# Reordering a gated cross-attention and mixture-of-experts kernel around one tensor queue

## Chip, cores and metric
The kernel runs on 8 cores of one Trainium2 chip, each with its own 2 of the 16 batches; the cores exchange nothing. The metric is the device time of one execution in microseconds, set by the slowest core. Three runs of the kernel before gave 37.22, 37.37 and 37.42 us, median 37.37.

## What is computed
x is (16, 128, 128): batch, token, feature. The context has the same shape. Cut to what matters:

```python
q = proj(layernorm(x), Wq, bq); v = proj(ctx, Wv, bv); k = proj(ctx, Wk, bk)   # 16 heads of 8
scores = where(mask == 0, -1e9, q @ v.T / sqrt(8))
attn = softmax(scores, -1) @ k
x = x + tanh(g_xattn) * (attn @ Wo.T + bo)               # called x1 below
h = layernorm(x)
s = sigmoid(h @ gate_weight.T)                           # 8 experts in 2 groups of 4
best group by the sum of its two best of s + gate_bias, then its top 2; weights s, normed, * 2.5
routed = sum_e w_e * relu(h @ up_e.T)**2 @ down_e.T      # 64 inner features an expert
shared = relu(h @ shared_up.T)**2 @ shared_down.T        # 256 inner features
x = x + tanh(g_ffn) * (routed + shared)
```

Both layernorms have no weights and an epsilon of 1e-5. Note that the keys' role in the scores is played by v.

## The kernel before
Every core holds two batches, j = 0 and 1. The program is written out by hand: each engine has its own list of calls, in program order, and semaphores tie them together. PSUM has eight banks of 512 float32 columns; `bank(j, b)` is one of the four of batch j. So most waits are either for data or for a bank to come free.

TensorE first runs seven matmuls on zeros. Then x is transposed (for bn_stats on VectorE), Wq is centred, and q is projected. `put_mask(j, g)` writes the mask into all four banks of a batch, and the scores are added to it, which is the *first pass*: `scores(j)`, 16 matmuls a batch in 32-row tiles (four quads g of 32 rows, four heads i each). Its only use is the maximum over the keys (`maxima`, VectorE, one a bank), which is put in spare rows of q. The *second pass* (`shifted_scores(j)`) computes the scores transposed and less their maximum; `exponentials(j, g)` on ScalarE turn each bank into probabilities. Then `denominators` (weights' sums, against ones) and `sum_over_keys` (against the keys), each four groups of four column tiles a batch.

`invert` and `divide` on VectorE give attnT. `residual(j)` and `project_out(j)` make two results of it: x1 in natural layout (tokens on partitions, two matmuls) and `ncT`, the negated centred transpose of x1 (two matmuls). The second layernorm is never applied to the data: `second_moments`, `second_mean`, `second_eps` (VectorE, L751 to L761) read x1's variance from the natural x1, and GpSimd turns it into rstd2 and gain (L307, L309). The router uses rstd2 as the scale inside `router_exp` (ScalarE, L389), and the feed-forward part multiplies its results by the gain.

`feed_up(j, n)` makes the 4 routed (n = 0) and 2 shared (n = 1) chunks of 128 inner features, ScalarE does Relu and Square (`positive`, `square`), and VectorE runs the router: from `denominators(j)` (L765) to `choose(j)` (L820), a chain of small dependent operations ending in `w_rep`, the weights repeated. `spread_weights(j)` transposes it, `weigh(j, n)` (VectorE, L833) multiplies half of the routed chunks, `shared_down` and `routed_down` project down, and `add_routed(j)` (L840) writes x2, which SP stores.

Inputs come by SP's queue in this order: xq (x transposed, Wq, small things), masks, cv (context, Wv, Wk), then a wait for cv, then ffn (Wo twice, gate, up weights) and down.

TensorE's order from the first pass on, with j in brackets: scores(0), project_keys, masks, scores(1), transpose_with_max(0), masks, second pass (0), transpose_with_max(1), masks, denominators and sum of quad 0 (0), second pass (1), centre_out_weights, the rest of denominators and sums (0), denominators (1), residual(0), one sum (1), project_out(0), the rest of the sums (1), and so on.

## Time and profile before

| quantity | value |
|---|---|
| median of 3 runs | 37.37 us |
| the profiled execution | 37.44 us |
| its span, slowest core (3) | 35.7 us |
| spans of the other cores | 34.8 to 35.5 us |
| TensorE busy | 30.3 us (85%) |
| TensorE weight loads | 21.9 us |
| VectorE busy | 20.7 us (58%) |
| ScalarE busy | 15.8 us (44%) |
| GpSimd busy | 9.6 us (27%) |
| chain that ended last | TensorE 76%, ScalarE 9%, issue 4%, VectorE 3% |

The span runs from the first to the last instruction of a core; the profiled execution's own time has 1.74 us more around it. Busy times are of core 3. The chain is followed back from the last instruction to whatever released it. A float32 matmul leaves two records, so a count of x64 is 32 matmuls. Matmuls are pipelined: the start of the next one, not the end of one, tells its price.

### The profile page before, as it was taken

What the parts mean: (1) busy time and instruction counts of PE and PEld (TensorE: products, weight loads), DVE (VectorE), ACT (ScalarE), POOL (GpSimd) and SP (SyncE); (2) the same over time, 40 slices, a digit from 0 to 9 for tenths busy, and PEclk for the clock granted to TensorE, in tenths of its full rate; (3) what the DMA queues carried; (4) which work ended last, traced back from release to release, by engine and by line L of the source; (5) the groups of instructions that cost most, each with busy time, mean ns of one, the idle gap of its engine ahead of it and who ended that gap; (6) DMA issues with size and microseconds to landing.
All of it is one profiled execution on the core that took longest, in us unless ns stands there. A gap on an engine that the chain in (4) does not pass through costs nothing.

```text
span 35.7 us, 909 instructions; the slowest of 8 cores (34.8 to 35.7 us)
## 1 busy us (share of the span) xinstructions
PE 30.3 (85%) x344; PEld 21.9 (61%) x344; DVE 20.7 (58%) x71; ACT 15.8 (44%) x41; POOL 9.6 (27%) x30
## 2 busy tenths in 40 slices
PE   0899999994998999999999999999999935889100
PEld 0333789370981773753758996679999915669000
DVE  0830077648369959937102697553599899865300
ACT  1951132019914009379519910050769899440000
POOL 3830905880006000000000810027018224306100
PEclk9999999999999999999999999999999999999999
DMA  0089902078962000000000000000000000000220
GB/s 0 2 204 220 156 5 92 0 144 294 360 217 86 0 18 0 0 0 0 0 0 0 0 18 0 0 0 0 0 0 9 0 0 0 0 0 18 73 67 6
DMA packets 1012, 1.78 MB, mean 50 GB/s; under 512 B 112, under 2 KB 624, under 8 KB 1008
## 3 DMA queue, kind: packets, MB, share of 16 engines
q1 hardware_dynamic: 1008, 1.72, 18.5%
q8 instruction: 3, 0.05, 0.6%
q14 instruction: 1, 0.01, 0.1%
HBM read 1.59 MB, written 0.13 MB: 48 GB/s over the span
## 4 chain that ended last, share of the span: by engine, by line
PE 76%; ACT 9%; issue 4%; DVE 3%; DVEq 0%
PE ps L540 11%; PE ps L444 9%; PE ps L517 8%; PE ps L581 7%; PE ps L498 6%; PE ps L484 5%; PE ps L602 3%; PE ps L594 3%; PE ps L459 3%; ACT relu L394 2%; PE ps L565 2%; PE ps L466 2%; PE ps L510 2%; PE ps L571 2%; PE ps L532 2%
## 5 line engine op out<-in xcount | busy, mean ns | idle before, releaser
L731 DVE TENSOR_REDUCE q_sb<-ps 128x4 f32<-128x512 f32 x8 | 5.0, 682 | 1.3 <-PE ps L498 1.3
L375 ACT ACTIVATE probsT<-ps 128x512 f32<-128x512 f32 x8 | 4.1, 602 | 2.0 <-PE ps L517 2.0
L444 PE MATMUL ps<-warm 128*128 128x512 bf16 x7 | 3.2, 630 | 1.0 <-DVE warm L843 1.0
L581 PE MATMUL ps<-ncT,ffn_sb 128*128 128x128 f32 x24 | 3.5, 282 | 0.0
L602 PE MATMUL ps<-down_sb,act_w 128*128 128x128 f32 x16 | 2.5, 290 | 1.1 <-DVE act_w L833 0.9
L303 POOL TENSOR_SCALAR x_biased<-xq_sb,out_bias 128x256 f32<-128x256 f32 x1 | 0.9, 932 | 8.4 <-DVE out_bias L737 8.4
L581 PEld LDWEIGHTS ps<-ncT,ffn_sb 128*128 128x128 f32 x24 | 3.0, 193 | 0.0
L602 PEld LDWEIGHTS ps<-down_sb,act_w 128*128 128x128 f32 x16 | 2.0, 190 | 1.4 <-DVE act_w L833 1.4
L484 PE MATMUL ps<-mask_add,ident 128*128 128x512 bf16 x8 | 2.6, 438 | 0.1
L540 PE MATMUL ps<-probsT,keys 128*32 128x128 f32 x64 | 2.5, 276 | 0.0
L307 POOL TENSOR_TENSOR rstd<-var_eps,power 128x1 f32<-128x1 f32 x2 | 1.1, 560 | 4.9 <-DVE var_eps L761 4.9
L444 PEld LDWEIGHTS ps<-warm 128*128 128x128 bf16 x7 | 0.9, 140 | 2.4 <-issue 1.4
L540 PE MATMUL ps<-probsT,ones 128*32 128x128 f32 x64 | 2.3, 276 | 0.0
L394 ACT ACTIVATE relu<-ps 128x256 f32<-128x256 f32 (+1 forms) x4 | 2.0, 488 | 0.7 <-PE ps L581 0.6
L744 DVE RECIPROCAL inv_den<-ps 128x128 f32<-128x128 f32 x2 | 1.9, 958 | 0.5 <-PE ps L540 0.5
L692 DVE BATCH_NORM_STATS2 stat<-ps 128x6 f32<-128x128 f32 x2 | 0.6, 299 | 2.7 <-PE ps L448 2.7
L400 ACT ACTIVATE act<-relu 128x256 f32<-128x256 f32 (+1 forms) x4 | 2.1, 520 | 0.1
L361 ACT ACTIVATE q_top<-ps,xq_sb 128x128 f32<-128x128 f32 x4 | 1.1, 368 | 2.2 <-PE ps L479 2.2
L517 PE MATMUL ps<-q_top,vA 32*128 32x256 f32 x16 | 1.9, 426 | 0.1
L540 PEld LDWEIGHTS ps<-probsT,ones 128*32 128x32 f32 x64 | 1.6, 109 | 0.5 <-issue 0.4
L498 PE MATMUL ps<-vA,q_first 32*128 32x128 f32 x32 | 1.5, 296 | 0.5 <-ACT vA L346 0.5
L498 PEld LDWEIGHTS ps<-vA,q_first 32*128 32x128 f32 x32 | 1.1, 185 | 1.2 <-ACT vA L346 0.9
(108 smaller groups left out, 64.3 us busy)
## 6 DMA issues: line engine op xcount, KB each, us to landing
ffn_sb<-ffn_w SPq DMA_DIRECT2D x1, 576.0 KB, 4.2
down_sb<-down_w SPq DMA_DIRECT2D x1, 384.0 KB, 5.0
cv_sb<-cv_w SPq DMA_DIRECT2D x1, 256.0 KB, 4.7
xq_sb<-xq_w SPq DMA_DIRECT2D x1, 208.0 KB, 2.7
mask_in<-masks SPq DMA_DIRECT2D x1, 128.0 KB, 2.4
out<-x SPq DMA_DIRECT2D x2, 64.0 KB, 1.6
```

The costliest lines, as they stand in the source:

```text
L375: act_e.activation(probsT[:, j, g, :, :].rearrange("p i q -> p (i q)"), bank(j, g), ACT.Exp).then_inc(s_probs, 1)
L394: act_e.activation(relu[:, j, a:b, :].rearrange("p c t -> p (c t)"), up_ps(j, a, b), ACT.Relu, scale=-1.0)\
L400: act_e.activation(act[:, j, a:b, :].rearrange("p c t -> p (c t)"), relu[:, j, a:b, :].rearrange("p c t -> p (c t)"), ACT.Square).then_inc ...
L444: pe.matmul(bank(1, 3), warm[:, :], warm[:, :].unsqueeze(1).to_broadcast([P, IN_GROUP, P]), start=True, stop=True)
L484: pe.matmul(bank(j, g), ident16[:, :], mask_add[:, j, :].unsqueeze(1).to_broadcast([P, IN_GROUP, P]), start=True, stop=False)
L498: last = pe.matmul(bank(j, g, i * P, P), q_first[rows, j, i, :], v[rows, j, :], start=False, stop=(i == IN_GROUP - 1), tile_position=(g * ...
L517: done = pe.matmul(bank(j, g, n * PAIR * P, PAIR * P), (vA, vB)[n][rows, j, :], q_top[rows, j, n * PAIR:(n + 1) * PAIR, :], start=(n == 0 ...
L540: done = pe.matmul(ps[i * QUAD:(i + 1) * QUAD, place:place + P], of(g, i), probsT[:, j, g, i, :], start=first, stop=last, tile_position=(0 ...
L581: last = pe.matmul(up_ps(j, c, c + 1), ffn_c("up")[:, c * P:(c + 1) * P], ncT[:, j, :], start=True, stop=True)
L602: last = pe.matmul(routed_ps(j), act_w[:, j, c, :], down_sb[:, c * P:(c + 1) * P], start=(c == 0), stop=(c == ROUTED_CHUNKS - 1))
L731: dve.tensor_reduce(tops, bank(j, g).rearrange("p (n i k) -> p n i k", n=2, k=P), AX.X, ALU.max).then_inc(s_max, 1)
L744: dve.reciprocal(inv_den[:, j, :], bank(j, 1, 0, P)).then_inc(s_inv, 1)
```

## The change
It does five things at once.

1. Inputs: Wk leaves the cv transfer and goes with Wo, gate and the small router inputs into a transfer `out_w` of its own, issued directly behind cv; the up weights are a transfer behind the wait for cv.
2. Front: x of batch 1 is transposed ahead of the query bias; q of batch 0 is transposed once, after two masks instead of four; VectorE makes all four copies of q for the first pass, ScalarE none. Keys and centred output weights are projected after both first passes, and ScalarE scales the output weights.
3. Second pass: batch 0 goes quads 0, 1, 3, 2, with quad 2 last (its bank holds the output weights until then); batch 1's second pass follows at once, ahead of all denominators and sums.
4. x1: `project_out` makes only ncT. `deviations` squares it on ScalarE from PSUM, `variance` is a matmul of the squares against a column of 1/128, `second_eps` adds epsilon on ScalarE. The natural x1 is made later by `project_uncentred`, copied at the end of ScalarE's list.
5. Router and weighing: GpSimd takes batch 1's first router step, the norm of batch 0 and its reciprocal (as a power), and the weighing of batch 0's second half, from a copy of the weights that ScalarE makes; VectorE runs the two routers one after the other and then weighs the other three halves. Several semaphores become one a batch.

```diff
+QUAD_ORDER = ((0, 1, 3, 2), (0, 1, 2, 3))
...
-CV_COLS, CV_WIDTH = columns((("ctx", LOCAL * P), ("wv", P), ("wk", P)))
-FFN_COLS, FFN_WIDTH = columns((("wo_n", P), ("wo", P), ("gate", EXPERTS), ("gate_b", EXPERTS),
-                               ("before", EXPERTS * EXPERTS), ("pad", 48), ("up", FEATURES)))
-
-
-def build(nc, xq_w, cv_w, masks, ffn_w, down_w, out):
+CV_COLS, CV_WIDTH = columns((("ctx", LOCAL * P), ("wv", P)))
+OUT_COLS, OUT_WIDTH = columns((("wk", P), ("wo_n", P), ("wo", P), ("gate", EXPERTS), ("gate_b", EXPERTS),
+                               ("before", EXPERTS * EXPERTS), ("pad", 48)))
...
+        def ncT_ps(j):
+            return bank(j, 2, 0, P)
 
         def x1_ps(j):
-            return bank(j, 2, 0, P)
-
-        def ncT_ps(j):
-            return bank(j, 3, 0, P)
+            return bank(j, 2, P, P)
+
+        def var_ps(j):
+            return bank(j, 0, 2 * P, 1)
...
             sp.dma_start(cv_sb[:, :], cv_w[:, :]).then_inc(s_cv, 16)
+            sp.dma_start(out_sb[:, :], out_w[:, :]).then_inc(s_wo, 16)
             sp.wait_ge(s_cv, 16)
-            sp.dma_start(ffn_sb[:, :], ffn_w[:, :]).then_inc(s_ffn, 16)
+            sp.dma_start(up_sb[:, :], up_w[:, :]).then_inc(s_up_in, 16)
             sp.dma_start(down_sb[:, :], down_w[:, :]).then_inc(s_down, 16)
...
+            def denominators(j):
+                pool.wait_ge(s_rexp, j + 1)
+                pool.tensor_scalar(r_den[:, j, :], r_exp[:, j, :], 1.0, None, ALU.add).then_inc(s_router[j], 1)
...
+            def weigh(j, n):
+                a, b = n * HALF_CHUNKS, (n + 1) * HALF_CHUNKS
+                pool.wait_ge(s_act[j][0], 1)
+                pool.wait_ge(s_weights, 1)
+                pool.tensor_tensor(act_w[:, j, a:b, :], weights[:, :].unsqueeze(1).to_broadcast([P, HALF_CHUNKS, P]),
+                                   act[:, j, a:b, :], ALU.mult).then_inc(s_act_w[j], 1)
...
+            second_deviation(0)
+            gains(0)
+            second_deviation(1)
+            denominators(1)
+            gains(1)
             norm(0)
+            invert_norm(0)
+            weigh(0, 1)
             routed_gain(0)
             add_shared(0)
-            norm(1)
-            routed_gain(1)
             add_shared(1)
...
+            def deviations(j):
+                act_e.wait_ge(s_ncT_ps, j + 1)
+                act_e.activation(squares[:, j, :], ncT_ps(j), ACT.Square).then_inc(s_sq, 1)
+
+            def second_eps(j):
+                act_e.wait_ge(s_var, j + 1)
+                act_e.wait_ge(s_consts, 2)
+                act_e.activation(var_eps2[:, j:j + 1], var_ps(j), ACT.Identity, bias=eps[:, :]).then_inc(s_ve2, 1)
+
+            def keep_weights(j):
+                act_e.wait_ge(s_weights_ps, j + 1)
+                act_e.activation(weights[:, :], weights_ps(j), ACT.Copy).then_inc(s_weights, 1)
...
             query_weights()
             query_bias()
-            queries_last()
             values(0)
             values(1)
             copy_keys(0)
             copy_keys(1)
             queries_with_max(0)
-            for g in range(GROUPS):
-                exponentials(0, g)
-            for g in range(GROUPS):
-                exponentials(1, g)
+            out_weights()
+            for j in range(LOCAL):
+                for g in QUAD_ORDER[j]:
+                    exponentials(j, g)
+            deviations(0)
             centred(0)
-            keep_x1(0)
+            second_eps(0)
             router_exp(0)
-            positive(0, 1)
-            square(0, 1)
+            deviations(1)
             centred(1)
             positive(0, 0)
+            second_eps(1)
+            square(0, 0)
+            positive(0, 1)
             router_exp(1)
-            square(0, 0)
+            square(0, 1)
             positive(1, 0)
+            keep_weights(0)
             square(1, 0)
-            gate_shared(0)
             positive(1, 1)
             square(1, 1)
+            keep_x1(0)
+            gate_shared(0)
             keep_x1(1)
             gate_shared(1)
...
+            def shifted_scores_0():
+
+                put_mask_shifted(0, 1)
+                pe.wait_ge(s_keys, LOCAL)
+                put_mask_shifted(0, 0)
+                pe.wait_ge(s_q_top[0][0], 1)
+                shifted_pair(0, 0, 0, False, False)
+                shifted_pair(0, 0, 1, False, False)
+                pe.wait_ge(s_q_top[0][1], 1)
+                shifted_pair(0, 0, 3, True, False)
+                shifted_pair(0, 1, 0, False, True)
+                shifted_pair(0, 1, 1, False, True)
+                shifted_pair(0, 1, 3, False, False)
+                mask_last(0)
+                transpose_with_max(1)
+                pe.wait_ge(s_wo_nc, 1)
+                put_mask_shifted(0, 2)
+                shifted_pair(0, 0, 2, False, False)
+                shifted_pair(0, 1, 2, False, True)
...
             def residual(j):
-                pe.wait_ge(s_probs, GROUPS * (j + 1))
+                pe.wait_ge(s_probs, GROUPS * j + QUAD_ORDER[j].index(2) + 1)
                 pe.wait_ge(s_x_biased, 1)
-                pe.wait_ge(s_wo_nc, 1)
-                mine = x_biased[:, j * P:(j + 1) * P]
-                pe.matmul(x1_ps(j), mine, ident[:, :], start=True, stop=False)
-                pe.matmul(ncT_ps(j), neg_centre[:, :], mine, start=True, stop=False)
+                pe.matmul(ncT_ps(j), neg_centre[:, :], x_biased[:, j * P:(j + 1) * P], start=True, stop=False)
 
             def project_out(j):
                 pe.wait_ge(s_attnT, j + 1)
+                pe.matmul(ncT_ps(j), wo_nc[:, :], attnT[:, j, :], start=False, stop=True).then_inc(s_ncT_ps, 1)
+
+            def variance(j):
+                pe.wait_ge(s_sq, j + 1)
+                pe.wait_ge(s_consts, 2)
+                pe.matmul(var_ps(j), squares[:, j, :], per_feature[:, :], start=True, stop=True).then_inc(s_var, 1)
+
+            def project_uncentred(j):
+                pe.wait_ge(s_ncT, j + 1)
                 pe.wait_ge(s_wo_scaled, 1)
+                pe.matmul(x1_ps(j), x_biased[:, j * P:(j + 1) * P], ident[:, :], start=True, stop=False)
                 pe.matmul(x1_ps(j), attnT[:, j, :], wo_scaled[:, :], start=False, stop=True).then_inc(s_x1_ps, 1)
...
             transpose_x(0)
             centre_query_weights()
+            transpose_x(1)
             query_bias()
-            transpose_x(1)
             project_queries(0)
             project_queries(1)
             pe.wait_ge(s_ident16, 1)
             put_mask(0, 1)
             pe.wait_ge(s_bq, 1)
             put_mask(0, 2)
-            pe.wait_ge(s_stat, 1)
-            put_mask(0, 0)
-            pe.wait_ge(s_stat, 2)
-            put_mask(0, 3)
             transpose_queries(0)
             pe.wait_ge(s_cv, 16)
             project_values()
             transpose_queries(1)
+            pe.wait_ge(s_stat, LOCAL)
+            put_mask(0, 0)
+            put_mask(0, 3)
             scores(0)
-            project_keys()
+            put_mask(1, 1)
             put_mask(1, 2)
+            pe.wait_ge(s_q_first[1][1], 1)
+            put_mask(1, 3)
             pe.wait_ge(s_vB, LOCAL)
             put_mask(1, 0)
-            pe.wait_ge(s_keys, LOCAL)
-            put_mask(1, 1)
-            pe.wait_ge(s_q_first[1][1], 1)
-            put_mask(1, 3)
             scores(1)
+            project_keys()
+            centre_out_weights()
             transpose_with_max(0)
-            for g in range(GROUPS - 1):
-                put_mask_shifted(0, g)
-            shifted_scores(0)
-            mask_last(0)
-            transpose_with_max(1)
+            shifted_scores_0()
             for g in range(GROUPS - 1):
                 put_mask_shifted(1, g)
+            shifted_scores_1()
             pe.wait_ge(s_ones, 1)
-            denominators(0, 0)
-            sum_over_keys(0, 0)
-            shifted_scores(1)
-            mask_last(1)
-            centre_out_weights()
-            denominators(0, 1)
-            denominators(0, 2)
-            denominators(0, 3)
-            sum_over_keys(0, 1)
-            sum_over_keys(0, 2)
-            sum_over_keys(0, 3)
+            for g in QUAD_ORDER[0]:
+                denominators(0, g)
+            for g in QUAD_ORDER[0]:
+                sum_over_keys(0, g)
+            residual(0)
             denominators(1, 0)
             denominators(1, 1)
+            project_out(0)
             denominators(1, 2)
             denominators(1, 3)
-            residual(0)
+            residual(1)
             sum_over_keys(1, 0)
-            project_out(0)
+            variance(0)
+            gate_logits(0)
             sum_over_keys(1, 1)
             sum_over_keys(1, 2)
             sum_over_keys(1, 3)
-            residual(1)
-            gate_logits(0)
+            feed_up(0, 0, (0, 2))
+            project_out(1)
+            feed_up(0, 0, (1, 2))
+            variance(1)
+            gate_logits(1)
             feed_up(0, 1)
-            project_out(1)
-            feed_up(0, 0)
+            project_uncentred(0)
+            feed_up(1, 0)
+            feed_up(1, 1)
+            spread_weights(0)
+            project_uncentred(1)
             pe.wait_ge(s_down, 16)
             shared_down(0)
-            gate_logits(1)
-            feed_up(1, 0)
-            spread_weights(0)
-            feed_up(1, 1)
-            routed_down(0, 0)
             shared_down(1)
             spread_weights(1)
+            routed_down(0, 0)
             routed_down(0, 1)
             routed_down(1, 0)
             routed_down(1, 1)
...
+            def weigh_first():
+                dve.wait_ge(s_act[0][0], 1)
+                dve.wait_ge(s_weights, 1)
+                dve.tensor_tensor(act_w[:, 0, 0:HALF_CHUNKS, :], weights[:, :].unsqueeze(1).to_broadcast([P, HALF_CHUNKS, P]),
+                                  act[:, 0, 0:HALF_CHUNKS, :], ALU.mult).then_inc(s_act_w[0], 1)
...
             first_queries(0, 0)
+            first_queries(0, 1)
             first_queries(1, 0)
             first_queries(1, 1)
             for j in range(LOCAL):
                 for g in range(GROUPS):
                     maxima(j, g)
             queries_with_max(1)
-            out_weights()
-            invert(0)
-            divide(0)
-            invert(1)
-            second_moments(0)
-            second_mean(0)
-            second_eps(0)
-            divide(1)
+            for j in range(LOCAL):
+                invert(j)
+                divide(j)
             dve.wait_ge(s_lowest, 1)
             denominators(0)
-            score(0)
-            bias_choices(0)
-            second_moments(1)
-            best_of_groups(0)
-            second_mean(1)
-            add_best(0)
-            second_eps(1)
-            better_group(0)
-            compare(0)
-            break_ties(0)
-            rank(0)
-            choose(0)
-            denominators(1)
-            score(1)
-            bias_choices(1)
-            invert_norm(0)
-            best_of_groups(1)
-            add_best(1)
-            better_group(1)
-            weigh(0, 0)
-            compare(1)
-            break_ties(1)
-            rank(1)
-            choose(1)
-            weigh(0, 1)
+            for j in range(LOCAL):
+                score(j)
+                bias_choices(j)
+                best_of_groups(j)
+                add_best(j)
+                better_group(j)
+                compare(j)
+                break_ties(j)
+                rank(j)
+                choose(j)
+            weigh_first()
             weigh(1, 0)
             weigh(1, 1)
+            norm(1)
             invert_norm(1)
             add_routed(0)
+            routed_gain(1)
             add_routed(1)
```

## Rows read from the trace of the kernel before

**Rows 1.** Cores: span and mean granted clock of TensorE.
```profile
core 0: 34.8 us, clock 1.000
...
core 3: 35.7 us, clock 1.000
```

**Rows 2.** Chain that ended last, core 3: start us, us, what.
```profile
8.95 1.17 PE ps L498 x32
...
14.10 1.64 PE ps L517 x16
...
17.50 1.07 PE ps L517 x16
...
19.34 2.32 PE ps L540 x80
...
25.85 0.89 PE ps L581 x8
...
31.56 0.44 DVE act_w L833
...
32.04 1.17 PE ps L602 x8
...
33.34 0.35 DVE x L840
```

**Rows 3.** TensorE in order of time, core 3: start us, us, instruction.
```profile
6.23 1.44 PE L484 MATMUL ps<-mask_add,ident 128*128 128x512 bf16 x4
7.50 0.27 PE L471 MATMUL ps<-ident,q_sb 128*128 128x128 f32 x1
...
12.94 0.44 PE L479 MATMUL ps<-ident,q_sb 128*128 128x128 f32 x2
```

**Rows 4.** VectorE in order of time, core 3.
```profile
7.92 1.30 DVE L714 TENSOR_TENSOR q_first<-ps,xq_sb 128x256 f32<-128x256 f32 x3 [0.49 <-PE ps L473]
...
13.03 2.48 DVE L731 TENSOR_REDUCE q_sb<-ps 128x4 f32<-128x512 f32 x4 [0.40 <-PE ps L498]
...
27.98 0.17 DVE L765 TENSOR_SCALAR r_den<-r_exp 128x8 f32<-128x8 f32 x1
...
29.36 0.42 DVE L833 TENSOR_TENSOR act_w<-ps,act 128x256 f32<-128x256 f32 x1
...
29.96 0.21 DVE L810 TENSOR_TENSOR r_beats<-r_eq,ffn_sb 128x64 f32<-128x64 f32 x1
...
30.53 0.29 DVE L820 SCALAR_TENSOR_TENSOR w_rep<-r_rank,r_score 128x128 f32<-128x128 f32 x1
```

**Rows 5.** ScalarE in order of time, core 3.
```profile
15.36 2.07 ACT L375 ACTIVATE probsT<-ps 128x512 f32<-128x512 f32 x4 [0.80 <-PE ps L517]
18.59 2.06 ACT L375 ACTIVATE probsT<-ps 128x512 f32<-128x512 f32 x4 [1.17 <-PE ps L517]
23.34 0.28 ACT L379 ACTIVATE ncT<-ps 128x128 f32<-128x128 f32 x1 [2.68 <-PE ps L572]
...
27.41 0.27 ACT L389 ACTIVATE r_exp<-ps,rstd 128x8 f32<-128x8 f32 x1
```

**Rows 6.** GpSimd in order of time, core 3.
```profile
19.75 0.93 POOL L303 TENSOR_SCALAR x_biased<-xq_sb,out_bias 128x256 f32<-128x256 f32 x1 [8.43 <-DVE out_bias L737]
...
26.64 0.55 POOL L307 TENSOR_TENSOR rstd<-var_eps,power 128x1 f32<-128x1 f32 x1 [1.72 <-DVE var_eps L761]
...
29.95 0.55 POOL L324 TENSOR_TENSOR x_shared<-shared,x 128x128 f32<-128x128 f32 x1 [0.93 <-ACT shared L406]
...
32.71 0.45 POOL L324 TENSOR_TENSOR x_shared<-shared,x 128x128 f32<-128x128 f32 x1
```

**Rows 7.** Transfers: KB, us from issue to landing.
```profile
cv_sb<-cv_w SPq DMA_DIRECT2D x1, 256.0 KB, 4.7
```

**Rows 8.** Costliest groups: busy us, mean ns, idle before.
```profile
L744 DVE RECIPROCAL inv_den<-ps 128x128 f32<-128x128 f32 x2 | 1.9, 958 | 0.5 <-PE ps L540 0.5
```

219 lines of the change are left out of this document (115 added, 104 removed).

## Prediction

> **What bounds the kernel now.** I read the spans of the cores first, then the chain of waits of the slowest one, then each engine's instructions in order of time, then the transfers. The cores end within 0.9 us of one another and none shows a lowered mean clock [rows 1]; all my sums are for core 3, the slowest. The profiled execution took 37.44 us, 0.07 above the median of 37.37; the span is 35.7, so 1.74 us lie around it, and I keep those fixed. The last write of x2 ends at 33.34 + 0.35 = 33.69, and what follows it (store and wait) takes 2.0 us and doesn't change.
>
> The chain [rows 2] is mostly TensorE's own queue, in program order. The prices in it: a 128x128 float32 matmul 0.89 / 4 = 0.22 us (each has two records); a group of four column tiles of weights or sums 2.32 / 10 = 0.23 us; a whole second pass 1.07 us; a first pass 1.1. TensorE is thus the bound between 8.9 and 28 us, and the question for each edit is which work stands ahead of the one that others wait for. The clearest case is batch 0: ScalarE finishes its exponentials at 15.36 + 2.07 = 17.43 [rows 5], yet its centred transpose reaches ScalarE only at 23.34 [rows 5], because batch 1's second pass, and then all of batch 1's denominators, are issued before the projection. After 28 us the bound is VectorE: router of batch 1, weighing, then eight chunks of routed matmuls and the last write [rows 2, 4].
>
> **Front, to the first pass.** Before, four mask matmuls stand between the projections and the transpose of q: 6.23 to 7.50 [rows 3]. Now two do (estimate 0.43 each at this early pace, between 1.27 / 4 = 0.32 and 1.44 / 2 = 0.72 by those rows), one of the two transposes is gone, and x1's transpose comes one matmul earlier. The transposed q is then ready at about 7.4, not 7.9 (VectorE took it at 7.92 [rows 4]). ScalarE no longer copies half of it ahead of the values; VectorE does, 0.43 more there, beside ScalarE's values. Values are projected at 7.2 and ScalarE has the first by 8.3: the first pass starts at 8.3 instead of 8.95, 0.63 earlier. It ends 1.17 later, at 9.5; batch 0's maxima take 2.48 and batch 1's 2.48 directly behind [rows 4], since keys are no longer projected between the passes (0.55 less for TensorE) and the scores of batch 1 are there at 11.4. Maxima end at 14.5 instead of 15.51.
>
> The keys and the output weights now come behind both first passes: two plus one and a half matmuls, 11.4 to 12.25, in which TensorE would have waited for maximum four of batch 0 (12.0) anyway. Cost on the path 0.25. The transposes with maxima start at 12.25 against 12.94 [rows 3]: 0.69 ahead. wk, wo and the gate now come in a transfer of their own of 256 KB, issued directly behind cv. cv itself shrinks from 256 to 192 KB; it landed 4.7 us after its issue at 1.7 [rows 7], so at 6.4, and is wanted at 7.2. SP's queue holds one issue more (0.4) ahead of its wait for cv, which ends later than that anyway; the up and down weights behind it are wanted after 22.
>
> **Second pass.** Batch 0's pass began at 14.10 [rows 2], so now at 13.4; without quad 2 it is through at 14.8 (1.64 less one matmul). Behind it stand the last mask, batch 1's transposes and quad 2's mask, 0.22 each, and then quad 2's two matmuls, one after the other on the same row tile. Beside others these cost nothing extra; alone, a 256-column one is twice 0.22, so 0.86 for both (bounds 0.53, were they to overlap like a round of the pass, and 1.07). Batch 0's part ends at 16.3, and most of the 0.69 is given back. A new wait, for wo_nc, stands in TensorE's queue ahead of quad 2, with all of batch 1 behind it; wo_nc is there at 14.25, a microsecond before. But the weights and sums of quad 0, 0.57, no longer stand between the passes. Batch 1's masks (0.65) and its pass put the first of its exponentials at 18.06, against 18.59 [rows 5]. The two output-weight operations move from VectorE to ScalarE, in front of batch 0's exponentials: 13.8 to 14.25, hidden, since the first shifted scores are there at 14.6. If that cover goes they cost 0.45. x_biased, 0.93 on GpSimd [rows 6], moves to 14 from 19.75: hidden in both.
>
> **Weights, sums, projection.** TensorE is free at 18.2. Eight groups of batch 0 (1.8), one residual matmul and two groups of batch 1: 20.64. VectorE's reciprocal, 0.96 [rows 8], and the division are done by 20.55. The projection is one matmul instead of two, its transpose is in PSUM at 21.05, and ScalarE takes it at 21.08, against 23.34: 2.26 earlier. This is the largest step, and it is order, not less work.
>
> **Variance.** The old chain is bn_stats, bn_aggr and add on VectorE; the new one is Square on ScalarE (0.28, the price of the copy [rows 5]), a one-column matmul with its latency (0.3) and one small ScalarE operation (0.25; neither is in this trace, bounds for each 0.2 and 0.6). For batch 0 r_exp is written near 23.3. For batch 1: sums end 22.64, half of the up projection fits until 23.08 while VectorE divides, projection at 23.18, transpose at ScalarE 23.62. Then square, copy, Relu of batch 0, variance's last step, Square, half a Relu come first in ScalarE's queue, and r_exp of batch 1 stands seventh: 25.6 instead of 27.41 [rows 5], 1.8 ahead. Its rstd2 (GpSimd 0.55 [rows 6]) is ready at 25.4. The natural x1 (two matmuls of 0.22 and a copy a batch) has moved into TensorE's spare time behind the up projections and to the end of ScalarE's queue.
>
> **Router and end.** Batch 1's chain ran from 27.98 to 30.53 + 0.29 = 30.82, 2.84, with one weighing of 0.42 inside it that delayed it by an estimated 0.2 [rows 4]. Now its first step is on GpSimd (about the same 0.2 and two handoffs), nothing stands inside it, and it ends at 25.87 + 0.35 + 2.44, near 28.65. VectorE's weighing of batch 0's first half is queued behind the whole router, 28.6 to 29.0. GpSimd weighs the other half, 128x256 of two inputs: no such row; 0.45 is the 128x128 one and 0.93 the 128x256 with one input [rows 6]; I take 0.85, from 27.65 to 28.5, covered by 0.5 us. Behind it on GpSimd stand the routed gain and both additions of x1, done at 29.8, and wanted at 30.2. Then TensorE: eight matmuls of batch 0 from 29.05 to 29.95; batch 1's weighings end at 29.9 meanwhile; its eight take 1.17 [rows 2] with the last latency, ending 31.1; last write 31.15 to 31.5. That is 2.2 before 33.69. Sum: 37.44 - 2.2 = 35.25, and with small handoffs that I surely missed 35.3.
>
> **Which rule speaks against it.** When GpSimd added 128x128 at 29.95, VectorE's two-input 128x64 operation of 29.96 kept its 0.21, and the GpSimd one took 0.55 instead of the 0.45 of the one at 32.71 [rows 4, 6]. Something is shared, and the one that came second paid a little. The Trainium skill, "SBUF — State Buffer", in what it says of the shared port pair (the glossary row and the points on contention), has it that a VectorE operation with two SBUF inputs and a GpSimd operation that reads SBUF exclude each other for a whole instruction, whichever starts second waiting. The trace agrees in sign, 0.10 us, but no wait of a whole instruction is in it.
>
> **Rivals.** (1) The two engines shut each other out: GpSimd's 0.85 from 27.65 falls on batch 1's router (its two-input comparisons lie near 27.6 to 28.4). If VectorE is second, its chain stands until 28.5 and w_rep comes 0.65 later; all behind it too: 35.3 + 0.65 = 35.95. For it: 0.55 against 0.45. Against: the router's chain around that row kept its pace. That is also the result that the page named above would give.
> (2) The output weights' transfer crowds cv. The trace has no transfer in flight beside cv's end. If cv lands at 7.8 and not by 7.2, all shifts by 0.6: 35.9. For it: nothing is held back any more. Against: cv is ahead in the same queue and smaller.
> (3) The order is looser than I have it: TensorE runs ahead, and more of ScalarE's queue is idle. ScalarE lets r_exp(1) be as early as 25.0, and the quad 2 matmuls cost only 0.5: 34.8.
> (4) Slower: TensorE's granted clock falls to 1.2 GHz for lack of work in the new wait for maxima or q_top near 13 us, and stays there. Every matmul above would double; once over 2.2 us of the queue between 13 and 25 runs at that level the gain is gone, and with half of it (6 us) the time is 41. The granted clock was 1.000 throughout although TensorE idles there before as well [rows 1]; the new pauses are no longer than the old.
> (5) No change: had the bound been the transfers or ScalarE's total the order would not matter, 37.4. The chain speaks against it.
>
> **How the numbers follow.** Chances: forecast 0.50, (1) 0.22, (2) 0.08, (3) 0.11, (4) 0.05, (5) 0.04. The likeliest gives 35.3, with its own range 34.9 to 35.7. (1) to (3) reach from 34.8 to 35.95; with the bounds of the unpriced steps (quad 2 0.4, variance 0.4 each way) I take 34.7 to 36.3, which leaves (4), (5) and tails out. Half a per cent is 0.19 us, about what can be told from no change: faster 0.91, same 0.04, slower 0.05.
>
> **What the new profile would show.** First pass at 8.3 on the slowest core; maxima of both batches back to back, 5 us; exponentials of batch 1 at about 18.1; transpose of batch 0 copied near 21.1; r_exp of batch 1 near 25.6; GpSimd's weighing at 0.7 to 0.95 us; last write ending at 31.5. Wrong would be: two-input VectorE operations of 0.5 us or more beside that weighing (rival 1); the values' projection waiting for cv (2); a granted clock under 1 (4); or quad 2 costing more than a microsecond, so that exponentials of batch 1 stay at 18.6.

## The result: 4% slower, and the profile after

The changed kernel took 39.04 us (median of 6 runs, 38.81 to 39.60) against 37.39 us for the kernel before on the same chip (6 runs, 37.22 to 37.43): ratio 1.044, 95% interval 1.040 to 1.048. The prediction was 35.3 us and faster, so it missed its direction, and by 3.7 us. Ratios here leave out executions in which one half of the chip ran slower than the other at a lower clock, and executions over 1.5% slower than the kernel's fastest.

The cores of the changed kernel, as in [rows 1]:

```profile
core 0: 36.5 us, clock 0.991
...
core 3: 36.6 us, clock 0.998
```

The profiled execution took 39.17 us, so 2.57 us lie around the span where 1.74 lay before. The chain that ended last, core 3, as in [rows 2] (start us, us, what):

```profile
1.70 5.27 DMA cv_sb<-cv_w
...
8.26 1.17 PE ps L554 x32
...
13.53 1.64 PE ps L566 x12
15.17 0.32 PE ps L572
...
15.93 1.06 PE ps L566 x4
...
17.74 1.08 PE ps L566 x16
...
19.14 1.88 PE ps L611 x64
21.02 0.42 PE ps L634 x2
21.44 0.57 PE ps L611 x16
22.01 0.42 PE ps L638 x2
22.43 0.57 PE ps L611 x16
...
24.32 0.79 PE ps L611 x24
...
25.75 0.33 PE ps L638 x2
...
32.03 2.07 PE ps L687 x16
...
34.22 0.35 DVE x L916
```

Read it from the top. The first pass starts at 8.26, as forecast. Batch 0's second pass without quad 2 (x12) takes 1.64 us, the same as all 16 records took in [rows 2]; then quad 2 alone (x4) takes 1.06 us, as much as batch 1's whole pass (1.08). And each 128x128 matmul that stands between groups of column tiles (L634, L638) takes 0.42 us, and the two groups behind it 0.57 where 0.46 is the pace of the row of 64.

ScalarE, as in [rows 5]: batch 0's four copies of q_top, batch 1's exponentials, ncT of batch 0, and both r_exp.

```profile
12.85 1.14 ACT L388 ACTIVATE q_top<-ps,xq_sb 128x128 f32<-128x128 f32 x4 [0.22 <-PE ps L535]
...
18.83 2.07 ACT L410 ACTIVATE probsT<-ps 128x512 f32<-128x512 f32 x4 [1.21 <-PE ps L566]
...
22.64 0.27 ACT L414 ACTIVATE ncT<-ps 128x128 f32<-128x128 f32 x1
...
25.07 0.27 ACT L437 ACTIVATE r_exp<-ps,rstd 128x8 f32<-128x8 f32 x1 [0.68 <-POOL rstd L317]
...
28.00 0.27 ACT L437 ACTIVATE r_exp<-ps,rstd 128x8 f32<-128x8 f32 x1
```

Batch 1's r_exp is at 28.00, later than the 27.41 of [rows 5], although everything up to the maxima came 0.69 us sooner. VectorE, as in [rows 4], and GpSimd, as in [rows 6]:

```profile
9.45 4.88 DVE L810 TENSOR_REDUCE q_sb<-ps 128x4 f32<-128x512 f32 x8 [0.83 <-PE ps L554]
...
29.94 0.22 DVE L862 TENSOR_TENSOR r_eq<-r_masked 128x64 f32<-128x64 f32 x1
30.08 0.75 DVE L863 TENSOR_TENSOR r_beats<-r_masked 128x64 f32<-128x64 f32 x1
...
31.34 0.29 DVE L879 SCALAR_TENSOR_TENSOR w_rep<-r_rank,r_score 128x128 f32<-128x128 f32 x1
```
```profile
29.96 0.79 POOL L346 TENSOR_TENSOR act_w<-weights,act 128x256 f32<-128x256 f32 x1
```

All eight maxima run back to back, as forecast. The second comparison of the router takes 0.75 us instead of 0.22 while GpSimd's weighing runs from 29.96 to 30.75.

**A ruler without the start's scatter.** From the start of the first maximum to the start of the last write of x2 took 23.20 us on all eight cores of the kernel before (33.34 - 10.14 on core 3), and 24.77 on all eight of the changed one (34.22 - 9.45), within 0.02. What scatters between cores lies ahead of it (or, in some runs below, in the last store or in the clock of single cores). So two numbers stand beside every run below: this stretch, and what lay around the spans. The loss then has two parts: 1.57 us in the stretch, and 0.57 us around the spans (mean 2.29 against 1.72), of which an earlier start of the slowest core gave some back. The first maximum came at 9.2 to 10.1 before (median of the cores 9.27) and at 9.0 to 9.5 after (9.18): only the late cores gained much.

### The profile page after: what moved, and what is told of

Same layout as the page of the kernel before. It is cut to its first block, busy times and chain, and to the rows that moved or that the text cites. A ratio compares the mean times of both kernels' runs of the same rounds, so it can differ in the third digit from the quotient of the medians.

```text
span 36.5 us, 928 instructions; the slowest of 8 cores (36.2 to 36.6 us)
## 1 busy us (share of the span) xinstructions
PE 31.6 (87%) x347; PEld 22.1 (60%) x347; DVE 19.9 (55%) x63; ACT 16.5 (45%) x46; POOL 11.0 (30%) x34
## 2 busy tenths in 40 slices
DMA packets 1156, 1.77 MB, mean 49 GB/s; under 512 B 128, under 2 KB 768, under 8 KB 1152
## 3 DMA queue, kind: packets, MB, share of 16 engines
q1 hardware_dynamic: 1152, 1.72, 15.7%
## 4 chain that ended last, share of the span: by engine, by line
PE 80%; ACT 7%; DVE 3%; issue 2%; DVEq 0%
PE ps L611 11%; PE ps L566 10%; PE ps L496 9%; PE ps L664 7%; PE ps L554 6%; PE ps L687 6%; PE ps L540 4%; PE ps L560 3%; ACT act L448 3%; ACT relu L442 2%; PE ps L634 2%; PE ps L638 2%; PE ps L678 2%; PE ps L511 2%; PE ps L572 2%
## 5 line engine op out<-in xcount | busy, mean ns | idle before, releaser
L664 PE MATMUL ps<-ncT,up_sb 128*128 128x128 f32 x24 | 3.5, 283 | 0.0
L664 PEld LDWEIGHTS ps<-ncT,up_sb 128*128 128x128 f32 x24 | 3.0, 192 | 0.2 <-issue 0.2
L566 PE MATMUL ps<-q_top,vA 32*128 32x256 f32 x16 | 2.6, 426 | 0.3 <-ACT q_top L388 0.3
L566 PE MATMUL ps<-q_top,vB 32*128 32x256 f32 x16 | 2.3, 385 | 0.0
L566 PEld LDWEIGHTS ps<-q_top,vA 32*128 32x128 f32 x16 | 1.2, 182 | 1.7 <-ACT q_top L388 1.0
L442 ACT ACTIVATE relu<-ps 128x512 f32<-128x512 f32 (+1 forms) x4 | 1.9, 486 | 0.4 <-PE ps L664 0.4
L448 ACT ACTIVATE act<-relu 128x512 f32<-128x512 f32 (+1 forms) x4 | 2.1, 522 | 0.0
L678 PE MATMUL ps<-down_sb,act 128*128 128x128 f32 x8 | 1.3, 288 | 0.7 <-ACT act L448 0.7
```

Of the source, the lines that this page charges most:

```text
L442: act_e.activation(relu[:, j, a:b, :].rearrange("p c t -> p (c t)"), up_ps(j, a, b), ACT.Relu, scale=-1.0)\
L448: act_e.activation(act[:, j, a:b, :].rearrange("p c t -> p (c t)"), relu[:, j, a:b, :].rearrange("p c t -> p (c t)"), ACT.Square).then_inc ...
L566: done = pe.matmul(bank(j, g, n * PAIR * P, PAIR * P), (vA, vB)[n][rows, j, :], q_top[rows, j, n * PAIR:(n + 1) * PAIR, :], start=first, s ...
L664: last = pe.matmul(up_ps(j, c, c + 1), up_sb[:, c * P:(c + 1) * P], ncT[:, j, :], start=True, stop=True)
L678: last = pe.matmul(shared_ps(j), act[:, j, c, :], down_sb[:, c * P:(c + 1) * P], start=(c == ROUTED_CHUNKS), stop=(c == CHUNKS - 1))
```

## The experiments

The stretch is that of the profiled execution, on all cores unless the row says otherwise; the time around the spans is the mean of the executions that the ratio keeps.

| kernel | ratio to before, 95% interval | stretch us | around the spans us |
|---|---|---|---|
| before | 1 | 23.20 | 1.72 |
| changed | 1.044 [1.040, 1.048] | 24.77 | 2.29 |
| e1 before + transfers split | 1.002 [0.998, 1.006] | 23.20 | 1.81 |
| e8 before + 16 semaphores | 0.997 [0.993, 1.001] | 23.20 | 1.75 |
| e2 before + front | 0.991 [0.988, 0.995] | 23.20 | 2.06 |
| e10 before + variance by squares | 1.029 [1.024, 1.035] | 24.10 | 1.82 |
| e12 e2 + sizes sorted | 0.985 [0.981, 0.989] | 22.87 | 2.04 |
| e3 changed, weighing on VectorE | 1.033 [1.028, 1.037] | 24.40 | 2.13 |
| e4 changed, quad 2 in place | 1.005 [1.001, 1.009] | 23.76 | 1.79 |
| e9 e4, quad 0 between the passes | 1.002 [0.999, 1.005] | 23.68 | 1.79 |
| e5 changed, sizes sorted | 1.035 [1.029, 1.041] | 24.13 (24.44 on 3 cores) | 2.50 |
| e13 e3 + e4 | 1.004 [1.000, 1.007] | 23.39 | 1.83 |
| e7 e3 + e4 + e5 | 0.996 [0.991, 1.001] | 22.74 | 1.93 |
| e11 e7, one store | 1.003 [0.999, 1.007] | 22.74 | 1.74 |
| e16 changed, variance as before | 1.101 [1.094, 1.108] | 25.37 (26.47 and 26.96 on 2 cores) | 2.66 |
| e14 changed, warm-up in pieces | 1.026 [1.020, 1.031] | 24.77 | 1.82 |
| e15 e7, warm-up in pieces | 0.980 [0.972, 0.987] | 22.74 | 1.76 |
| e18 e15, variance as before | 1.031 [1.025, 1.037] | 23.14 (24.74 on 1 core) | 1.89 |

**e1, e8: inputs and semaphores.** The edit of e1 is point 1 of the change in the kernel before; that of e8 is the last line here.

```diff
+            sp.dma_start(ffn_sb[:, :], ffn_w[:, :]).then_inc(s_ffn, 16)
             sp.wait_ge(s_cv, 16)
-            sp.dma_start(ffn_sb[:, :], ffn_w[:, :]).then_inc(s_ffn, 16)
+            sp.dma_start(up_sb[:, :], up_w[:, :]).then_inc(s_up_in, 16)
...
+        s_unused = [sem(f"s_unused{n}") for n in range(16)]
```


> The kernel before with the change's transfers alone: Wk, Wo and gate in one transfer right behind cv, the up weights in another; six inputs instead of five. The changed kernel has about 2.6 us around its slowest span where the one before has 1.7. Theory (a sixth input tensor and its transfer cost time outside the spans): 37.8 to 38.2 us with spans as before. Rival (what lies around the spans comes from something else, such as the number of semaphores or the skew between cores): 37.4 us, no change.

> The kernel before with 16 semaphores more that nothing uses, to see what the 0.4 to 0.8 us more around the changed kernel's spans are. Theory (each semaphore costs some time before the first or after the last instruction): 37.5 to 37.9 us at unchanged spans of 34.8 to 35.7. Rival (it is something else): 37.35 us.

Neither moved the time. The sixth transfer and the extra semaphores are out, as causes of the 0.57 us around the spans too.

**e2: the front alone** (point 2 up to the first pass, in the kernel before).

```diff
-            queries_last()
...
             put_mask(0, 2)
-            pe.wait_ge(s_stat, 1)
-            put_mask(0, 0)
-            pe.wait_ge(s_stat, 2)
-            put_mask(0, 3)
             transpose_queries(0)
...
             transpose_queries(1)
+            pe.wait_ge(s_stat, LOCAL)
+            put_mask(0, 0)
+            put_mask(0, 3)
             scores(0)
...
             first_queries(0, 0)
+            first_queries(0, 1)
```


> The kernel before with the change's front alone: x1's transpose ahead of the query bias, two mask matmuls and one transpose less ahead of the transposed q, all four copies of q on VectorE. Theory (the front gain is real, 0.7 us at the first pass by the changed kernel's rows, and TensorE's queue hands it on undiminished): 36.7 to 37.0 us. Rival (it is used up before the end, for instance in VectorE's maxima, which start no earlier relative to the rest): 37.3 us.

0.9% faster (0.3 us), with the stretch unchanged. The slowest core's span fell by 0.7 us (means 35.65 and 34.93), much as forecast for core 3, but 0.34 us more lay around it. On the median core the first maximum came only 0.08 us sooner (9.27 to 9.19).

**e3: GpSimd's weighing back on VectorE** (in the changed kernel).

```diff
             invert_norm(0)
-            weigh(0, 1)
             routed_gain(0)
```


> The changed kernel with batch 0's second half weighed on VectorE, behind the first half, and not on GpSimd. Theory (GpSimd's 0.79 us instruction shut VectorE's two-input comparison out for 0.53 us, but TensorE's shared_down of batch 1 ended only 0.1 us before the weights): the comparison falls from 0.75 to 0.22 us and the time falls by 0.0 to 0.3 us, as the second weighing (0.34) now stands in VectorE's queue. Rival (the lock is worth its whole 0.5 us to the end): 38.5 us. Second rival (the 0.75 us isn't from GpSimd): the comparison stays at 0.75.

VectorE, core 3:

```profile
29.81 0.22 DVE L862 TENSOR_TENSOR r_beats<-r_masked 128x64 f32<-128x64 f32 x1
```

The comparison is back at 0.22, and the stretch is 0.37 shorter although VectorE now does one weighing of 0.42 more. So moving that half to GpSimd cost more than it saved, and my expectation (0 to 0.3 us) was a little low.

**e4: quad 2 in place**, and the output weights projected behind both second passes, scaled on VectorE, as before.

```diff
-QUAD_ORDER = ((0, 1, 3, 2), (0, 1, 2, 3))
+QUAD_ORDER = ((0, 1, 2, 3), (0, 1, 2, 3))
...
                 mask_last(0)
                 transpose_with_max(1)
-                pe.wait_ge(s_wo_nc, 1)
-                put_mask_shifted(0, 2)
-                shifted_pair(0, 0, 2, False, False)
-                shifted_pair(0, 1, 2, False, True)
```


> The changed kernel with quad 2 of batch 0 back among the others, and the output weights projected behind both second passes and scaled on VectorE, as before. Theory (two matmuls alone on a row tile cost 1.06 us of TensorE's queue, a whole pass, and one more mask and one more switch of tile size 0.3; the output weights cost 0.5 in their new place): batch 1's exponentials start 0.9 to 1.4 us earlier, and the time falls by 0.5 to 0.9 us. Rival (TensorE's queue before the projections has slack and the end hangs on ScalarE's and VectorE's chain): under 0.2 us.

Its chain, core 7:

```profile
13.25 1.64 PE ps L557 x16
14.89 0.32 PE ps L563
...
16.08 1.32 PE ps L557 x15
```

The pass with quad 2 in it takes the same 1.64 us as without. The stretch is 1.01 us shorter. The edit moves the output weights too, so this is the sum of both; the turn of 1.06 us that quad 2 had alone is gone from TensorE's queue and accounts for it. So quad 2's second turn was paid for in full. This is the largest single term. The time fell by more, from ratio 1.044 to 1.005, as 0.50 us less lay around the spans; I had expected 0.5 to 0.9 us in all.

Why the pass did not get shorter without quad 2 stands in the code and in the trace. Ahead of quad 3 TensorE waits for the second half of q_top (`s_q_top[0][1]`). In the changed kernel ScalarE finishes it at 12.85 + 1.14 = 13.99, and quad 3's first record is at 14.04, 0.51 behind the start of the pass. From quad 3's first record to the next instruction it is 1.06 us in every pass that I can compare: batch 0 before and after, batch 1 after, and both in e4, whose batch 1 waits 0.27 for VectorE's half and takes 1.32 in all. Quad 2 alone takes 1.06 too. So a quad costs 1.06 us alone or beside the others, and the rest of the 1.64, some 0.5 us, goes with the wait for ScalarE, which is there with three quads as with four.

**e9** puts quad 0's weights and sum back between the passes, in e4's kernel:

```diff
+            denominators(0, 0)
+            sum_over_keys(0, 0)
             for g in range(GROUPS - 1):
                 put_mask_shifted(1, g)
```


> The changed kernel with quad 2 in place (37.39 us) and, in addition, batch 0's quad 0 weights and sum put back between the two second passes, as before. Theory (the order of these is neutral, since all of it is TensorE work ahead of the projections, but one more round trip between tile sizes costs 0.2 to 0.3): batch 1's exponentials 0.5 to 0.6 us later, the time 0 to 0.3 us up. Rival (moving batch 1's second pass ahead was worth its 0.5 us): 37.9 us.

The stretch is 0.08 us shorter with it, and the time is the same. That batch 1's second pass goes ahead of that work, a main point of the change, is worth nothing.

**e5: TensorE's matmuls sorted by tile size** (in the changed kernel).

```diff
-            denominators(1, 0)
-            denominators(1, 1)
-            project_out(0)
-            denominators(1, 2)
-            denominators(1, 3)
-            residual(1)
-            sum_over_keys(1, 0)
+            residual(1)
+            project_out(0)
+            for g in range(GROUPS):
+                sum_over_keys(1, g)
             variance(0)
```
(All of batch 1's denominators go ahead of residual(0).)

> The changed kernel with TensorE's order between the sums of batch 0 and the up projection sorted by tile size: all of batch 1's denominators, then both residuals and batch 0's projection, then all of batch 1's sums, then variance and gate. Same instructions, two round trips between column tiles and whole-array matmuls instead of four. Theory (a round trip costs 0.3 us of TensorE's queue: 0.42 for the first whole-array matmul instead of 0.22, 0.12 more for the first group of tiles): batch 1's sums end 0.6 us earlier and the time falls by 0.3 to 0.6 us. Rival (the 0.42 is a wait for something else, such as the division or the residual's data, and moves along): no change or up to 0.3 slower, since batch 0's projection comes later.

Its chain, core 3:

```profile
18.71 2.76 PE ps L611 x96
21.47 0.64 PE ps L634 x4
22.11 0.22 PE ps L638 x2
22.33 1.01 PE ps L611 x32
23.34 0.33 PE ps L643 x2
23.67 0.02 issue
23.69 0.27 ACT var_eps L423
```

Now the second residual and the projection take 0.22 each, and from the first denominator to the last sum it is 4.63 us, against 5.97 before the sorting (19.14 to 25.11, with variance and gate 0.54 inside). The stretch falls by 0.64 on five cores and 0.33 on three: part goes into a new wait for var_eps, the last row.

**e12** sorts the kernel before in the same way, on top of e2:

```diff
             residual(0)
-            sum_over_keys(1, 0)
+            residual(1)
             project_out(0)
+            sum_over_keys(1, 0)
             sum_over_keys(1, 1)
             sum_over_keys(1, 2)
             sum_over_keys(1, 3)
-            residual(1)
```


> The kernel before with the changed front (37.02 us alone) and TensorE's residuals and batch 0's projection next to one another, one round trip between tile sizes less and batch 0's projection behind one sum less. Theory: spans 0.3 us under the front's, 36.6 to 36.8 us. Rival (the order of before had hidden it): 37.0 us.

0.33 us less stretch, spans of 34.1 to 34.7 us, time 36.77 us: 1.5% faster than before, with two small edits.

**e13, e7, e11: sums of these.** e13 has the edits of e3 and e4, e7 those of e3, e4 and e5, and e11 is e7 with one store:

```diff
             for j in range(LOCAL):
                 sp.wait_ge(s_x2[j], 1)
-                sp.dma_start(out[:, j, :], x2[:, j, :]).then_inc(s_out[j], 16)
+            sp.dma_start(out[:, :, :], x2[:, :, :]).then_inc(s_out[0], 16)
```


> The changed kernel with quad 2 in place and the weighing back on VectorE, TensorE's order left as changed. Theory (spans add up: 35.3 less 0.5): spans 34.8, 36.9 us or less. It also tells whether the late landings of the last stores depend on the order sorted by tile size: if they come from how early and how evenly the cores end, some are seen here too; if from that order, none.

> The changed kernel with three undone at once: quad 2 in place, the second half weighed on VectorE, and the order sorted by tile size. If they add up: 37.4 - 0.5 - 0.4 = 36.4 to 36.6 us, faster than both kernels. Rival (they lie on parallel paths, and ScalarE's chain of Relu and Square of batch 1 takes over): 36.9 to 37.2.

> The kernel with three undone, whose work ends at 32.2 us on all cores but whose last store landed up to 3.5 us after its issue on some cores (1.2 on others), with both batches' outputs stored by one transfer after the last write. Theory (the late landings come from two stores close together): spans 34.1 to 34.5 on all cores, 36.5 to 36.9 us. Rival (they come from eight cores writing at the same moment): spans up to 36.7 again, 37.5 us.

The terms add up to 0.02: 24.77 - 0.37 - 1.01 = 23.39 (e13), and sorting takes 0.65 more, 22.74 (e7). The times do not follow: e13 took 37.47 us, where I had expected 36.9 or less, and e7's time is no better than that of the kernel before. Its ten executions took 36.92 to 38.67 us, median 37.77, and the 0.996 rests on three of them, 36.92 to 37.36; I had expected 36.4 to 36.6. In the profiled one the spans are 34.1 to 34.3 us on four cores and 35.4 to 36.7 on the others, all with the last write at 31.8 to 32.0: on those the last store landed late. One store instead of two (e11), which I expected to cure it at 36.5 to 36.9 us, did not: 37.59 us (median of ten), and on core 0 it was 3.74 us from the start of the last write to the end of the span, where the others had 2.5 to 2.8.

**e10: variance by squares alone, in the kernel before.**

```diff
+            deviations(0)
             centred(0)
             keep_x1(0)
+            second_eps(0)
             router_exp(0)
...
             residual(1)
+            variance(0)
             gate_logits(0)
```
(The matmuls of `feed_up(j, 0)` wait for var_eps as well, as in the changed kernel.)

> The kernel before with the variance alone changed: squares of the centred transpose on ScalarE, a one-column matmul, epsilon on ScalarE, no bn_stats; the natural x1 is still made beside it and everything else keeps its order. Theory (from ncT in PSUM to r_exp the new way takes 1.9 us for batch 1 and 2.6 for batch 0, where the old one took 1.6 from x1 in PSUM and 1.6 to 1.9): r_exp(1) 0.3 to 0.6 us later and the time 0.2 to 0.5 us up, 37.5 to 37.8. Rival (VectorE's router of batch 0, freed of two interleaved statistics, is faster by as much): 37.3 us.

ScalarE, core 3:

```profile
22.57 0.28 ACT L389 ACTIVATE squares<-ps 128x128 f32<-128x128 f32 x1 [2.68 <-PE ps L591]
...
24.13 0.26 ACT L394 ACTIVATE var_eps<-ps,eps 128x1 f32<-128x1 f32 x1 [0.94 <-PE ps L596]
25.07 0.27 ACT L404 ACTIVATE r_exp<-ps,rstd 128x8 f32<-128x8 f32 x1 [0.68 <-POOL rstd L313]
```

From the transpose to r_exp it is 2.5 us here, and 1.62 before (23.34 to 24.96): the one-column matmul itself is short, but it stands in TensorE's queue behind three sums and a residual, which bn_stats on VectorE did not. It costs 0.9 us of stretch and 1.0 of time, where I had expected 0.2 to 0.5.

**e16, e18: variance as before, in the changed order.** The change's point 4 undone: both pairs of matmuls again, bn_stats, bn_aggr and add on VectorE.

```diff
+                pe.matmul(x1_ps(j), mine, ident[:, :], start=True, stop=False)
                 pe.matmul(ncT_ps(j), neg_centre[:, :], mine, start=True, stop=False)
...
-            variance(0)
             gate_logits(0)
```


> The changed kernel with x1's variance as before: bn_stats, bn_aggr and add on VectorE from the natural x1, which is projected beside the centred one again. Theory (squares cost): in the kernel before they alone cost 1.05 us, as the one-column matmul stands behind sums and a residual in TensorE's queue; undone here they give back as much but for the 0.2 us that TensorE then spends on the two natural matmuls ahead of the second projection: first maximum to last write from 24.8 to 24.0, time 38.2, ratio 1.022. Rival: the path through the changed kernel is TensorE's queue to batch 1's projection, which the natural matmuls lengthen by 0.9 in total, and nothing is won: 39.0, ratio 1.044.

> All four parts undone (quad 2 in place, weighing on VectorE, sizes sorted, variance from the natural x1), with the fifteen pieces: what is left of the change is its front, batch 1's second pass ahead of all weights and sums, and the routers one after the other. If the four costs add up: first maximum to last write 22.7 less 0.5 to 0.8, so 22.0; spans 33.5, time 35.3, ratio 0.946, which is the prediction's own figure. Rival (no more in it): the variance was hidden once the other three were gone: as the run with three undone and pieces, 36.0, ratio 0.965.

My expectations failed, and the rival of e16 was the nearer one. The stretch gets longer by 0.60 (e16) and by 0.40 with the other three parts gone (e18 against e15). My reading, which no run here separates further, is that in this order TensorE's queue is what counts, and that the natural x1's two matmuls a batch are better late. What is shown is that the squares are a gain here and a loss in the kernel before; the same edit has a price only together with its order.

e16 is far slower than its stretch says, since on two cores TensorE's clock fell. The page of core 5 (the granted clock in tenths), its chain, and its stretches (us, busy us of each engine, clock, DMA share, GB/s):

```profile
PEclk9999999999999999999999999999999998555899
```
```profile
32.22 3.65 PE ps L659 x16
```
```profile
30.00:31.00 1.00, 0.24 (x2) 0.24 (x3) 0.97 (x5) 0.97 (x4) 1.00 (x3) 1.00 0.00 0
...
32.00:33.00 1.00, 0.99 (x5) 0.80 (x6) 0.85 (x4) 0.00 (x0) 0.47 (x1) 0.70 0.00 0
33.00:34.00 1.00, 1.00 (x7) 1.00 (x6) 0.29 (x3) 0.00 (x0) 0.00 (x0) 0.50 0.00 0
```

At the lower level (0.50, 1.2 GHz) the sixteen last records take 3.65 us, and 2.07 on the chain of the changed kernel. TensorE was busy 0.24 of the microsecond from 30 to 31. Core 3 of the same execution was busy 0.06 of it and kept 1.00, so what decides is not in these rows.

e18's time holds the same fall. Its core 7, the slowest of the profiled execution (36.4 us), has a granted clock of 0.50 from 31 to 33 us, its last sixteen records take 3.65 us where core 6 needs 2.06, and its stretch is 24.74 instead of 23.14:

```profile
30.20 3.65 PE ps L651 x16
```

So of e16 and e18 only the stretches of the other cores tell what the variance costs, and not the ratios.

**e14, e15: the instruction packets.** The page counts the packets of the instruction queue q8 within the span (packets, MB, share), first before, then changed:

```profile
q8 instruction: 3, 0.05, 0.6%
```
```profile
q8 instruction: 2, 0.03, 0.4%
```

The third packet of q8 (16 KB) is not gone: the trace's transfers have it at 37.2 to 38.3 us on the cores of the changed kernel, behind spans of 36.2 to 36.6, and at 31.0 to 32.2 in the kernel before. It took 0.9 to 1.4 us. Before, it came when 336 or 337 of TensorE's 344 matmul records had begun, on every core, so it seems to follow TensorE's progress. That is not all of it: in e4 it came at 31.7 on three cores and at 32.4 to 36.6 on the others. e14 and e15 move it by lengthening TensorE's stream ahead of all work:

```diff
-            def keep_busy():
-                pe.matmul(bank(1, 3), warm[:, :], warm[:, :].unsqueeze(1).to_broadcast([P, IN_GROUP, P]),
-                          start=True, stop=True)
+            def keep_busy(pieces):
+                width = BANK // pieces
+                for n in range(pieces):
+                    pe.matmul(bank(1, 3, n * width, width), warm[:, :],
+                              warm[:, :].unsqueeze(1).to_broadcast([P, width // P, P]), start=True, stop=True)
...
-                keep_busy()
+                keep_busy(1 if n < 2 else IN_GROUP)
```


> The changed kernel with five of its seven warm-up matmuls each in four pieces of 128 columns, fifteen more instructions in TensorE's stream and no more work. Theory (code): the 0.57 us by which the time exceeds the span more than before comes from a 16 KB instruction packet that TensorE's stream fetches after the span's end (at 37.2 to 38.3 us, spans 36.2 to 36.6); with the stream longer the fetch falls inside the span, near 31 us, and what lies around the span goes from 2.29 back to 1.8; spans as before at 36.4, time 38.5, ratio 1.030. Rival: the packet is a bystander, 2.3 stays around the span and the time is 39.0, ratio 1.044.

> The kernel with three parts undone (quad 2 in place, weighing on VectorE, sizes sorted), and the same fifteen pieces. Theory (code): there the 16 KB packet came at 32.6 to 33.0 on the cores whose last store landed up to 3.5 us late, and behind the end on the others; moved to near 30 us it disturbs no store: all cores' spans 34.2, 1.8 around them, time 36.0, ratio 0.965. Rival: stores land late for another reason, spans from 34.2 to 36.7 as they were, time 37.1 to 37.8, ratio 0.995.

In e14 the packet came at 29.3 to 33.7, the stretch stayed at 24.77, and 1.82 us lay around the spans instead of 2.29, as expected; the time fell from 39.0 to 38.25 us, the ratio from 1.044 to 1.026. In e15 it came at 28.1 to 31.3, ahead of the stores, and the cores end together:

```profile
core 0: 34.3 us, clock 1.000
...
core 6: 34.4 us, clock 1.000
core 7: 34.6 us, clock 0.992
```

All four executions took 36.29 to 36.80 us, median 36.47, 2.0% faster than before, where e7's ten had a median of 37.77 with the same work. It is the fastest kernel of the study, though its interval overlaps that of e12. The time is 0.5 above what I expected, as the slowest core's span was 34.75 in the mean and not 34.2.

e18 shows the other half. On cores 0, 2, 3 and 5 the packet came at 33.0 to 33.5, and from the start of the last write to the end of the span it was 3.5 to 4.0 us; on the other four it came at 28 to 31 or at 35.7, and it was 2.35 to 2.43. SP's waits for the stores, core 3, then core 4:

```profile
SPq L266 <- DMA out<-x: 2.8, 1, 2.8
```
```profile
SPq L266 <- DMA out<-x: 1.2, 1, 1.2
```

So the packet that falls on the stores delays them. In e7 it was the same: 32.6 to 33.0 on the four late cores, 35.2 or later on the others.

For the time around the span e14 shows that a longer stream lowered it, not by which path. In e4 and e9 the packet came behind the end (at 35.9 to 36.6) on three or four cores and 1.79 us lay around the spans, and in e2 and e12 it came inside, at 30.5 to 31.5, and 2.05 did. Within one kernel it varies as well: in e7 2.32 us lay around the one execution whose cores ended within 0.5 us of one another, and 1.69 to 1.77 around the nine with a late core. So part of it may be only how evenly the cores end, which no run here isolates.

## Why the prediction was wrong, step by step

The steps that failed are the prices of TensorE's own queue: quad 2's second turn, and most of all the sums and projections between tiles of another size. The sum put the end of the last write 2.2 us ahead of 33.69, at 31.49; it ended at 34.57, 3.08 late. With 0.83 us more around the span that is 3.9, the distance from 35.25 to 39.17. Where each piece arose, by the prediction's own milestones:

| step | predicted | measured | added here |
|---|---|---|---|
| first pass starts | 8.3 | 8.26 | 0 |
| TensorE free for the weights | 18.2 | 19.14 | 0.94 |
| batch 1's sums end | 22.64 | 25.11 | 1.53 |
| r_exp of batch 1 | 25.6 | 28.00 | -0.07 |
| w_rep of batch 1 ends | 28.65 | 31.63 | 0.58 |
| last write ends | 31.49 | 34.57 | 0.10 |
| around the span | 1.74 | 2.57 | 0.83 |

**Front.** Right to 0.04 us for core 3, as were the maxima (9.5, back to back). Too generous as a gain for the kernel: e2 took 0.7 us off the slowest span, but 0.34 came back around it, so the time fell by 0.3 us and not 0.6.

**Quad 2 (0.94).** The pass began at 13.53 and not 13.4. Then two sizes failed. "1.64 less one matmul" for the pass without quad 2: it took 1.64 with and without, since quad 3 waits for ScalarE's second half of q_top and takes 1.06 us from there (e4). The prediction took the 1.64 for the price of the matmuls and did not see this wait, which stands in the kernel before as well: [rows 2] have 1.64 for batch 0 and 1.07 for batch 1. And 0.86 for quad 2 alone: 1.06, the upper bound. Then trailing masks priced at 0.22 and less took 0.32. The text saw that "most of the 0.69 is given back"; e4 says that 1.01 was.

**Projection (1.53), the step that failed most.** "Eight groups of batch 0 (1.8), one residual matmul and two groups of batch 1" were summed at 0.22 and 0.23 each. The eight groups were right (1.88). But each whole-array matmul behind column tiles cost 0.42, 0.20 more, and the first groups behind one 0.10 to 0.13 more. From 19.14 to 25.11 that is 3 x 0.20 + 4 x 0.11 = 1.05 us; variance and gate took 0.54 (0.31 and 0.23 in the chain) where the sum had left 0.18, and the eight groups 0.08 more: 1.49 of the 1.53. The forecast called this step "order, not less work"; the order had its own price, and it could have been read from the kernel before, whose projections stood between sums as well (chain, core 3):

```profile
22.66 0.42 PE ps L571 x2
23.08 0.22 PE ps L572 x2
```

In place of 21.08, ncT of batch 0 was copied at 22.64.

**Variance.** Its length was about right: batch 1 took 1.88 us from Square to r_exp, forecast 2.0. But it was never set against what the old path took in its place, and e10 and e16 show that this comparison has either sign.

**Router and end (0.58).** Rival 1 came true: 0.75 - 0.22 = 0.53 us, on the chain, forecast 0.65 with a chance of 0.22. GpSimd's weighing took 0.79, forecast 0.85. That agrees with the rule of the Trainium skill, "SBUF — State Buffer", on the shared port pair, which has the second of the two wait for a whole instruction: the comparison began 0.12 us behind GpSimd's operation and ended at 30.83, 0.08 behind its end. The cover of 0.5 us that should have kept the two apart did not exist once all was late.

**Around the span (0.83).** "I keep those fixed" failed. A longer instruction stream for TensorE took 0.47 us of it away (e14); the rest of its cause is open.

**The other rivals.** The output weights' transfer did not crowd cv in a way that counts: the values waited 0.16 us, and e1 changed nothing. The fall to 1.2 GHz did not reach the work of the changed kernel: its core 0 has a clock of 0.78 from 35.0 us on, behind its last write at 33.93. In e16 and e18 it did.

**Why even the mended order is worth little.** Without the three costs the stretch is 22.74, 0.46 less than before, where 1.56 was forecast (2.2 less the front's 0.64), and e9 shows that the early second pass adds nothing to it. TensorE has hardly any idle time between 9 and 28 us in either kernel (core 3: busy 18.83 of the 19 us before, 18.72 after), so what is brought forward there is paid by what is put back. What counted in these runs was the work itself, the switches and quad 2's second turn.

Still open: how the instruction stream adds to the time around the span, what lowered the clock on two cores of e16 and one of e18, and why e5 has two lengths, 0.31 us apart.

## What to carry to other kernels

Where one engine's queue is the bound, price each step by its neighbours: a matmul beside others of its tile size, and one between two other sizes, are two prices, and a quad taken out of a pass of row tiles costs its own 1.06 us again and saves nothing in the pass. When a pass is longer than its twin, look for a wait inside it before pricing its matmuls. Measure a reordering from one event to another inside the kernel, so that cores that start late don't hide or make a gain. When the time and the spans disagree, look at when the instruction packets come before looking for a cause in the program's work.

## What the hardware showed that was not expected

- Switching TensorE from 128x32 column tiles to a whole-array float32 matmul cost 0.20 us (0.42 against 0.22), and 0.11 us on the way back (0.57 for two groups against 0.46).
- Two 32x256 row-tiled matmuls of one quad (four records) took 1.06 us alone, and four quads side by side 1.08; the pass of 1.64 has a wait of about 0.5 for ScalarE inside.
- A VectorE operation on two SBUF inputs took 0.75 us instead of 0.22 beside a GpSimd operation of 0.79 us.
- One 16 KB instruction packet during the last stores delayed their landing by 1.1 to 2.3 us (e18, e7). Fifteen more matmuls in the warm-up, without more work, moved it: the ratio to the kernel before fell from 1.044 to 1.026 (e14 against the changed kernel), and the median of all executions from 37.77 to 36.47 us (e15 against e7).
- TensorE's last sixteen records took 3.65 us at a granted clock of 0.50 (1.2 GHz) on single cores (core 5 of e16, core 7 of e18) and 2.06 or 2.07 at 1.00 on other cores.
- In the kernel before and the changed one, eight cores ran the 23 or 25 us from the first maximum on within 0.02 us of one another; nearly all of their scatter arose in the first 10 us.
